# First delta-rule step's projections ahead of the running sums, and the experts' weights issued in two parts

**Profile.** One profiled execution on the slowest core, in us unless ns is written; L12 is line 12 of the kernel. 1 busy time (PEld: TensorE's weight loads), 2 busy tenths in 40 slices (PEclk: granted clock), 3 DMA queues, 4 the chain that ended last, 5 costly groups with the idle time before them and its releaser, 6 DMA issues. The chain is left out here.

```text
span 4815.0 us, 142985 instructions
## 1 busy us (share of the span) xinstructions
PE 4134.3 (86%) x62044; PEld 2706.1 (56%) x62052; DVE 3237.9 (67%) x6019; ACT 2128.8 (44%) x3774; POOL 1514.5 (31%) x1605
## 2 busy tenths in 40 slices
PE   8527886677777887997999999999999999779999
PEld 6415654323325664443677777777777777445555
DVE  7897734788897787744677777777777777531111
ACT  3545533654444554322555555555555555221111
POOL 1001200198893220000344433443334433212222
PEclk9868987889889998998999999999999999789999
DMA  1000000133341001001000000000001000031111
GB/s 34 19 27 11 2 12 20 59 119 122 118 141 42 2 2 33 20 0 40 12 24 21 21 21 24 22 21 21 21 22 26 21 17 4 8 125 54 50 53 44
DMA packets 72967, 175.11 MB, mean 36 GB/s; under 512 B 14578, under 2 KB 27892, under 8 KB 69748
## 3 DMA queue, kind: packets, MB, share of 16 engines
q1 hardware_dynamic: 72340, 165.96, 11.1%
HBM read 163.04 MB, written 2.88 MB: 34 GB/s over the span
## 5 line engine op out<-in xcount | busy, mean ns | idle before, releaser
L1684 POOL TENSOR_TENSOR ssm_ub<-ssm_dtu,ssm_bcn 128x512 f32<-128x512 f32 x256 | 324.5, 1294 | 305.0 <-DMA ssm_bcn<-ssm_bct 302.6
L2437 POOL TENSOR_TENSOR dn_eb<-dn_ee,dn_cc 128x512 f32<-128x512 f32 x64 | 66.7, 1042 | 1043.4 <-DVE dn_cc L2551 1043.4
L2977 DVE TENSOR_TENSOR moe_hh<-moe_si,moe_pu 128x512 f32<-128x512 f32 x104 | 71.4, 687 | 450.6 <-PE moe_pu L2866 444.3
L2481 DVE SCALAR_TENSOR_TENSOR core_XN<-dn_bA,dn_w,core_XN 128x504 f32<-128x504 f32 (+2 forms) x384 | 280.6, 731 | 44.0 <-ACT core_XN L2318 24.0
L1583 ACT ACTIVATE ssm_da<-core_XN,ssm_al 128x504 f32<-128x504 f32 x240 | 163.2, 683 | 254.0 <-DVE ssm_ph L1751 169.4
L2144 PE MATMUL dn_bA<-core_XT,dn_w 128*128 128x512 f32 x512 | 259.3, 630 | 18.7 <-DVE core_XN L2481 13.4
L2910 ACT ACTIVATE moe_si<-moe_pg 128x512 f32<-128x512 f32 x104 | 62.1, 597 | 467.1 <-PE moe_pg L2866 467.1
L2929 POOL TENSOR_TENSOR moe_hw<-moe_hh,moe_cb 128x512 f32<-128x512 f32 x100 | 126.4, 1264 | 451.3 <-DVE moe_hh L2977 393.2
L1570 PE MATMUL ssm_py<-ssm_hc,core_ident 128*128 128x512 f32 x352 | 201.0, 674 | 65.0 <-DVE ssm_hc L1755 34.9
L2276 PE MATMUL dn_po<-dn_wo,dn_cT 128*128 128x256 f32 x1024 | 242.3, 390 | 3.3 <-issue 2.2
L1751 DVE TENSOR_TENSOR_SCAN ssm_ph<-ssm_da,ssm_ub 128x512 f32<-128x512 f32 x168 | 205.0, 1220 | 30.0 <-POOL ssm_ub L1684 17.1
(11 more groups left out here) (521 smaller groups left out, 10450.2 us busy)
## 6 DMA issues: line engine op xcount, KB each, us to landing
ssm_bcn<-ssm_bct SPq DMA_DIRECT2D x128, 512.0 KB, 3.7
dn_cb<-dn_cum SPq DMA_DIRECT2D x32, 512.0 KB, 4.8
dn_w<-in_dn_w SPq DMA_DIRECT2D x32, 388.0 KB, 3.3
moe_cb<-moe_rows SPq DMA_DIRECT2D x64, 192.0 KB, 2.8
moe_w<-in_moe_w SPq DMA_DIRECT2D x26, 384.0 KB, 9.8
moe_cb<-moe_rows SPq DMA_DIRECT2D x64, 128.0 KB, 3.0
dn_wo<-in_dn_w SPq DMA_DIRECT2D x16, 256.0 KB, 5.1
moe_cb<-moe_rows SPq DMA_DIRECT2D x64, 64.0 KB, 2.6
```

The source lines that it names most:

```text
L1684: pool.tensor_tensor(ub[u % NUB][:, :], dtu[q % 2][:, c, :], bcn[i % NB][:, 0, :], ALU.mult).then_inc(ub_ready, 1)
L2481: last = dve.scalar_tensor_tensor(dst[:, :, n:S], src[:, :, 0:S - n], w[i // NCH % 2][:, at:at + 1], dst[:, :, n:S], ALU.mult, ALU.add)
```

**Starting point.**

| what | value |
|---|---|
| median of 3 runs | 4816.47 us (4814.08 to 4819.29) |
| the profiled execution's own time, its span | 4816.8 us, 4815.0 us |
| mean granted TensorE clock | 0.936 |
| busy TensorE, VectorE, ScalarE, GpSimd | 86%, 67%, 44%, 31% |
| TensorE idle, and granted clock, 2248.5 to 2258.7 us (delta rule) | 10.2 us, 0.55 |
| the same, 4241.0 to 4246.0 us (experts) | 5.0 us, 0.68 |
| granted clock 4236 to 4241, 4246 to 4259.8 us | 1.00, 0.50 |
| four projection matmuls of 512 columns at granted clock 1.00 (from 2265.10 us) | 1.88 us |
| eight layer-norm transposes of 128 columns at 1.00 (from 4237.11 us) | 1.06 us |
| GpSimd, differences of one step (from 2281.16 us) | 1.20 us and 1.48 us |

**Reference program.**

```python
def _L3_attn_ref(hidden_states, Wqkv, Wz, Wb, Wa, conv_w, dt_bias, A_log, norm_w, Wout):
    # NVH = 32 value heads, NKH = 16 key heads, DK = DV = 128
    mixed_qkv = jnp.einsum('bsh,ch->bcs', hidden_states, Wqkv)
    z = jnp.einsum('bsh,vh->bsv', hidden_states, Wz).reshape(bsz, seq_len, NVH, DV)
    b = jnp.einsum('bsh,nh->bsn', hidden_states, Wb)
    a = jnp.einsum('bsh,nh->bsn', hidden_states, Wa)
    mixed_qkv = jax.nn.silu(_causal_depthwise_conv(mixed_qkv, conv_w)[:, :, :seq_len])
    ...
    beta = jax.nn.sigmoid(b)
    g = -jnp.exp(A_log.astype(jnp.float32)) * jax.nn.softplus(a.astype(jnp.float32) + dt_bias)
    ...
    def step(state, inp):                     # scanned over the tokens
        q_t, k_t, v_t, g_t, b_t = inp
        state = state * jnp.exp(g_t)[..., None, None]
        kv_mem = jnp.einsum('bhkv,bhk->bhv', state, k_t)
        delta = (v_t - kv_mem) * b_t[..., None]
        state = state + k_t[..., None] * delta[..., None, :]
        out = jnp.einsum('bhkv,bhk->bhv', state, q_t)
        return (state, out)
    ...
    return jnp.einsum('bsv,hv->bsh', core_n, Wout)

def _L3_ffn_ref(hidden_states, gate_w, wg, wu, wd, sg, su, sd):
    # 32 experts of width 96, top 6, and a shared one of width 192
    scores = jax.nn.sigmoid(x @ gate_w)
    topk_w, topk_i = jax.lax.top_k(scores, TOP_K)
    ...
    g = jnp.einsum('td,edf->tef', x, wg)
    u = jnp.einsum('td,edf->tef', x, wu)
    act = jax.nn.silu(g) * u
    routed = jnp.einsum('tef,efd,te->td', act, wd, combine)
    shared = jax.nn.silu(hidden_states @ sg) * (hidden_states @ su) @ sd
    return routed + shared

x = x + _L3_attn_ref(_layernorm(x, axis=-1), ...)
x = x + _L3_xattn_ref(_layernorm(x, axis=-1), ctx_2048, ...)
x = x + _L3_ffn_ref(_layernorm(x, axis=-1), ...)
```

**Modification.** In the delta rule's stage TensorE no longer computes the running sums before step 0, but inside it, behind the first three of its four projections, into another PSUM tile; ScalarE copies the sums behind the third `tap`. The exponentials of step 0's differences move on ScalarE from ahead of step 0 to just ahead of those of step 1. VectorE signals `gg` as soon as it is made, and takes the reciprocal of `bt` later, behind the convolution of the fourth projection of step 0. In the experts' stage the layer norm's block issues 8 of the 26 loads of weights, and the stage itself the other 18, ahead of SyncE's wait for the combine weights.

```diff
--- before.py
+++ after.py
@@ -2137,6 +2137,14 @@
                                            stop=True, tile_position=(b * S, b * S))
                     return mm
 
+                def running():
+                    take(pe, gg_ready)
+                    for q in range(NCH):
+                        mm = pe.matmul(pm[:, 0, q * P:(q + 1) * P], gg[:, q * TPC:(q + 1) * TPC, :].rearrange("p j h -> p (j h)"), lt[:, :],
+                                       start=True, stop=True)
+                    mm.then_inc(cum_ready, 1)
+                    pe.matmul(pm[:, 1, :], lt[:, :], gg[:, :, :].rearrange("p t h -> p (t h)"), start=True, stop=True).then_inc(cum_ready, 1)
+
                 def project(i, gi, bank):
                     wp = w[i // NCH % 2][:, 0:WC].rearrange("p (c n) -> p c n", c=DC)
                     q = i % NCH
@@ -2231,6 +2239,8 @@
                         level_x(m, 1)
                     if new:
                         project(i, 2, bC)
+                    if i == 0:
+                        running()
                     if mid:
                         level_z(m, 2)
                     if new:
@@ -2292,11 +2302,6 @@
                     if mid:
                         level_x(m, 5)
 
-                take(pe, gg_ready)
-                for q in range(NCH):
-                    mm = pe.matmul(bA[:, q * P:(q + 1) * P], gg[:, q * TPC:(q + 1) * TPC, :].rearrange("p j h -> p (j h)"), lt[:, :], start=True, stop=True)
-                mm.then_inc(cum_ready, 1)
-                pe.matmul(bB[:, :], lt[:, :], gg[:, :, :].rearrange("p t h -> p (t h)"), start=True, stop=True).then_inc(cum_ready, 1)
                 schedule(step)
 
             @block.scalar
@@ -2338,6 +2343,14 @@
                     take(act, vt_ready)
                     act.activation(vv[i % 2][:, h::2, :], bank[:, :].rearrange("p (j d) -> p j d", d=P), ACT.Copy).then_inc(vv_done, 1)
 
+                def running():
+                    take(act, cum_ready)
+                    act.activation(flat(csT[:, :, :]), pm[:, 0, :], ACT.Copy)
+                    act.drain().then_inc(turned_done, 1)
+                    take(act, cum_ready)
+                    act.activation(flat(cs[:, :, :]), pm[:, 1, :], ACT.Copy)
+                    act.drain().then_inc(cum_done, 1)
+
                 def step(i):
                     new, mid, old = i < NSTEP, 0 < i <= NSTEP, i >= 2
                     if new:
@@ -2387,6 +2402,8 @@
                         act.activation(sk[i % 2][:, :], ssk[i % 2][:, :], ACT.Ln)
                         act.drain()
                         act.activation(sk[i % 2][:, :], sk[i % 2][:, :], ACT.Exp, scale=0.5)
+                        if i == 0:
+                            decays(0)
                         if i + 1 < NSTEP:
                             decays(i + 1)
                         values(i, 0, bC)
@@ -2395,14 +2412,7 @@
                     if new:
                         values(i, 1, bA)
 
-                take(act, cum_ready)
-                act.activation(flat(csT[:, :, :]), bA[:, :], ACT.Copy)
-                act.drain().then_inc(turned_done, 1)
-                take(act, cum_ready)
-                act.activation(flat(cs[:, :, :]), bB[:, :], ACT.Copy)
-                act.drain().then_inc(cum_done, 1)
                 act.sem_inc(vv_done, 2)
-                decays(0)
                 schedule(step)
 
             @block.gpsimd
@@ -2469,9 +2479,7 @@
                 dve.tensor_tensor(gg[:, :, :], gg[:, :, :], sp_, ALU.add)
                 dve.tensor_scalar(bt[:, :, :], bt[:, :, :], 1.0, None, ALU.add)
                 dve.drain()
-                dve.scalar_tensor_tensor(gg[:, :, :], gg[:, :, :], -1.0, bcm(rw[:, 1, :], NT), ALU.mult, ALU.mult)
-                dve.reciprocal(bt[:, :, :], bt[:, :, :])
-                dve.drain().then_inc(gg_ready, 1)
+                dve.scalar_tensor_tensor(gg[:, :, :], gg[:, :, :], -1.0, bcm(rw[:, 1, :], NT), ALU.mult, ALU.mult).then_inc(gg_ready, 1)
 
                 def conv(i, gi, bank):
                     take(dve, tap_ready)
@@ -2535,6 +2543,8 @@
                         last.then_inc(cn_ready, 1)
                     if new:
                         conv(i, 3, bA)
+                    if i == 0:
+                        dve.reciprocal(bt[:, :, :], bt[:, :, :])
                     if mid:
                         update(m, 3)
                     kq = bD[:, :].rearrange("p (j w t) -> p j w t", w=2, t=S)
@@ -2774,7 +2784,7 @@
     E, F, EA = 32, 96, 34
     SH = 2 * F
     G = 26
-    NCB, LAG = 6, 2
+    NCB, LAG, NW = 6, 2, 8
     with ExitStack() as ctx:
         s = Scope(nc, g, ctx, "moe")
         gw = s.sb("gw", [P, DC, E])
@@ -2784,7 +2794,10 @@
 
         def early(sp):
             sp.dma_start(gw[:, :, :], a["moe_gate"]).then_inc(c_loaded, 16)
-            for k in range(G):
+            weights(sp, 0, NW)
+
+        def weights(sp, lo, hi):
+            for k in range(lo, hi):
                 sp.dma_start(w[:, k, :], a["moe_w"][k, :, :]).then_inc(w_loaded[k], 16)
 
         layer_norm(nc, g, "3f", early=early)
@@ -2827,6 +2840,7 @@
 
             @block.sync
             def _(sp):
+                weights(sp, NW, G)
                 sp.wait_ge(cT_ready, NCH)
                 sp.dma_start(rows_, cwT[:, :]).then_inc(rows_stored, 16)
                 sp.wait_ge(rows_stored, 16)
```

**Estimate beforehand.** It took both starts as bound by latency: step 0 behind the running sums, the experts behind SyncE's loads. Terms 7.8 + 4.9 + 2.6 = 15.3 us gave 4801.2 us, range 4795 to 4807.

**After the run.** New time over old: 0.9968, so close to no change.

The changed kernel takes 4805.81 us (median of 11 runs, 4800.71 to 4816.09); the kernel before took 4823.35 us in its 11 runs, of which one took 11938.01 us, for a reason that nothing on record shows, and is left out of the ratio. The ratio is 0.9968, 95% interval 0.9959 to 0.9977; on the 4816.47 us of before that is 15.4 us less (11.1 to 19.7). It is not the quotient of the two medians, which lie 17.5 us apart. Savings in us are worked out from ratios in this way throughout. The profiled execution took 4812.16 us, its span 4810.4 us.

A forecast was written before the change was run, and what follows sets the result against it.

The forecast's parts named there:

- the clock of the router: Router ahead of the experts: its matmuls start 1.1 us after transposes at full clock; up to 6.5 us, counted as 2.6 us.
- the early start: Ahead of the experts: with eight loads the layer norm's block ends with its last copy, gaining 4.9 us.
- the doubt that they would hold the clock: Router: its thin matmuls did not lift the clock in 13.8 us and may not hold it, so only 2.6 us counted.
- the experts' account: Experts' stage: 4.9 us from the block ending earlier, 2.6 us from the router's clock, later loads issued in time.
- The 18 later loads: Experts' stage: these should be issued by about 4254 us, before the combine weights are ready.
- the delay of the sums: Delta rule's start: projections ahead move the sums' copy from 2260.82 to about 2261.8, 1.0 us later, leaving a 7.8 us gain.

**Where the prediction failed, and where it held.**

**The main cause.** The change saves 15.4 us (ratio 0.9968, 0.9959 to 0.9977) in two places that add up. With the delta-rule part alone the kernel is 8.7 us faster, with the weights part alone 6.7 us. In the delta rule the cause is one move on ScalarE: the exponentials of step 0's decays no longer stand ahead of the taps, ScalarE's product on each projection that the convolution needs. The exponentials wait for sums that go to DRAM and back and for GpSimd's differences of them, and in the kernel before ScalarE stood at them for 15.29 us, most of it with the projections ready:

```profile
2278.41 0.63 ACT L2335 ACTIVATE dn_ee<-dn_gm 128x512 f32<-128x512 f32 x1 [15.29 <-POOL dn_gm L2423]
2278.95 0.67 ACT L2318 ACTIVATE core_XN<-dn_bA,dn_w 128x512 f32<-128x512 f32 x1
```

With that call alone moved in the kernel before, the time fell by 10.6 us (4.3 to 16.4), and the first product on GpSimd (`dn_eb`) came 35.4 us after the end of the first matmuls, those on `dn_wab`, instead of 44.3 us; GpSimd's 8.77 us of waiting ahead of it were gone. In the experts' stage the cause is that a block ends for all engines only when each is through, and SyncE's issues of 26 loads outlasted the layer norm whose block they were in: they ended near 4245.7 us, the last copy at 4240.85, and no engine could go on. With the loads alone issued in two parts, the stretch from the layer norm's table load to the router fell from 19.2 to 14.3 us.

**The step that failed: the base, and the spread of executions.** The prediction took 15.3 us off 4816.47 us, the median of 3 runs, and gave 4801.2 us, range 4795 to 4807. Over 11 runs the kernel before has a median of 4823.35 us, 6.9 us above that base. What the code outside the change varies by was put at nothing: in the profiled execution it took 12.7 us more, so that this execution took 4812.16 us, outside the range and only 4.6 us below the 4816.8 us of the profiled execution before. Three of the 11 runs lie above the range. Their median, 4805.81 us, lies in it, 4.6 us above the point. By ratio the saving is 15.4 us, 0.1 us from the forecast, and that closeness is luck: the interval is 11.1 to 19.7 us, and misses of the terms cancelled.

**The term of the sum that failed: the clock of the router.** For it 2.6 us were counted, and the router's matmuls took 12.04 us instead of 13.84: 1.8 us. They began at full clock, 1.03 us after the layer norm's transposes, and the clock fell to half 2.0 us later while TensorE was busy without a gap. In two more kernels with the early start they took 12.5 us, 1.3 us less. So the doubt that they would hold the clock was right, and the count for it was still too high. The rest of the experts' account held: the early start gained 5.0 us where 4.9 was predicted. The 18 later loads were out at 4253.0 us, 18 us before the combine weights were stored, and no row up to the end of the span shows TensorE waiting for them.

**Delta rule: the mechanism held, a size was off.** "The gain is then 8.77 us less the delay of the sums" is what the trace shows: 8.46 us, with the sums 0.18 us later. The delay was put at 1.0 us, so the gain at 7.8. The projections began at 2252.9 us on the time of the kernel before, not at 2253.5, and took 7.0 us, not 7.3. This term depends on where the clock rises: in the two other kernels with projections ahead, the copy of the sums came 13.6 and 13.7 us after the end of the `dn_wab` matmuls instead of 12.5, a delay of 1.2 to 1.4 us, and one of them gained 7.3 us at this place.

**What the prediction left unsaid.** It did not separate the moves, and charged the delay of the sums as the price of the gain. The later exponentials alone gained 8.9 us up to `dn_eb`, with the sums not delayed at all; the projections ahead of the sums, the other PSUM tile and the earlier signal of `gg` together show no gain (8.5 us with them in the changed kernel, 7.3 us with the delta-rule part alone). None of the three was run alone. The order on TensorE was not what held step 0: the factor that VectorE forms is ready 5.7 us early even with the sums first. And the place of the exponentials matters, not only that the projections lie ahead of the sums: put back right behind the sums' copies in the changed kernel, they cost 4.6 us of the gain.

**What the sum did not contain.** The delta rule's stage as a whole fell by 10.6 us, 2.1 us more than at `dn_eb`. This is not explained, and lies within what the stage varies by: unchanged, it took 1923.6 and 1920.4 us in two kernels, and the stretch from the first `dn_eb` to the third took 58.6 and 56.5 us in them, against 57.6 us in the changed kernel. Against the shorter of the two the change gives 7.3 us in this stage.

**What to carry to other kernels.**

Ask of each wait at a stage's start not when its operand comes, but what stands behind it in the same engine's order that needs nothing of it: one call moved on ScalarE, past work that was ready, gave the 8.9 us that reordering TensorE as well did not improve. Where a block ends only when its DMA issuer is through, count the issues against the block's own length: 26 loads took 17.6 us to issue in a layer norm of 14 us, while with eight of them issued there, and the others right behind it, TensorE waited for none. And forecast a gain as a ratio, or off a median that many runs support: single runs of the changed kernel spread over 15 us, as much as the whole effect.

**What the runs showed of the hardware.**

**The same matmuls, two times.** The 64 matmuls on `dn_wab`, 64 columns each, which no kernel changed, took 7.33 us in three traces and 12.0 to 12.2 us in the other three. Table of windows of the kernel with the exponentials moved alone: the clock fell to half inside them, though TensorE was never idle.

```profile
2245.50:2250.00 4.50, 4.46 (x30) 4.49 (x31) 0.00 (x0) 1.51 (x2) 0.00 (x0) 0.73 0.60 177
2250.00:2257.60 7.60, 7.55 (x36) 7.36 (x35) 0.00 (x0) 0.01 (x1) 0.00 (x0) 0.50 0.00 0
```

In the changed kernel the granted clock was 1.00 through all 64. That is a difference of 4.7 us that no edit made, a third of what the change gives; why the clock fell in some traces only is not shown. The Trainium skill, "TensorE: Matmul & The Clock Gate", section "What's actually happening", calls the count of matmuls that run cold variable from run to run of the same kernel; the traces here, one of each kernel, agree: the second eight transposes of the last layer norm, whose own code is the same in all six, took 1.56 us in the kernel before, 1.70 us in the changed one and 1.94 us in the other four, as the clock rose earlier or later. The 64 matmuls show as much for its fall.

**The clock rose while only transposes ran.** Ahead of the last layer norm's transposes (`pe.transpose`, float32, 128x128) TensorE had idled for 16.4 us. Then it ran nothing else, and the granted clock rose from 0.50 to 1.00. Table of windows of the kernel before:

```profile
4232.00:4236.00 4.00, 2.97 (x13) 2.63 (x14) 3.85 (x20) 3.68 (x11) 0.00 (x0) 0.50 0.94 331
4236.00:4241.00 5.00, 2.66 (x21) 2.00 (x19) 2.32 (x4) 4.36 (x9) 0.00 (x0) 1.00 1.03 411
```

The same page, section "Part 4: PE-mode transpose", has it that full clock does not engage for transpose mode. For these transposes it did. At full clock eight of them took 1.06 us, as long as eight plain float32 matmuls of 128 columns in the changed kernel (1.05 us); whether the mode of the page was on is not shown by any row.

**Where runs differ.** 9.0 of the 12.7 us by which the unchanged part of the program differed between the two traces lie in the state-space stage (590.8 and 599.8 us). GpSimd's waits for the loads of `ssm_bcn` in it come to 302.6 and 306.6 us; what else differs was not looked for.
